# Value products of two steps in one block, in the cross attention of a two-layer decoder

## The edit

The value products of a step are no longer done in each step: in every even step TensorE does those of the two steps before last, at the end of the step. The scores go behind the first unit, and all units of a step stand beside the scores. There are four `pT` buffers instead of three; the fourth lies in the room of `khl`, whose last use (a store to DRAM) the fourth exponential waits for. The copy of `acc`, the denominators and the output products move one step later.

```diff
--- before.py
+++ after.py
@@ -116,7 +116,9 @@
 
     def add_batch(self, ctx):
         sb = lambda n, s, d=F32: ctx.enter_context(self.nc.sbuf_tensor(f"{n}{len(self.Kst)}", s, d))
-        self.khl.append(self.khl[0] if self.khl else sb("khl", [P, 2, S], F16))
+        if not self.khl:
+            self.split_room = sb("khl", [P, 2 * S + 2], F16)
+        self.khl.append(self.split_room[:, 0:2 * S].rearrange("p (t s) -> p t s", t=2))
         self.v9.append(sb("v9_", [P, KT, HEADS, HD + 1]))
         self.flat.append(sb("Kst", [P, NPAIR * S], F16))
         self.Kst.append(self.flat[-1][:, :].rearrange("p (pair s) -> p pair s", s=S))
@@ -698,7 +700,7 @@
 RING = 3
 WARM = KT + LAG + 1
 VLAG = 2
-PBUF = VLAG + 1
+PBUF = VLAG + 2
 
 
 def units_of(step):
@@ -733,9 +735,9 @@
         add(3 * KT + 2 * q, "STACK", 4 + q)
     for gr in range(GROUPS):
         add(KT * (gr + 1) + 1, "SHIFT", gr)
-        add(after_scores(gr, 3), "DEN", gr)
+        add(after_scores(gr, 4), "DEN", gr)
         if gr % 4 == 3:
-            add(after_scores(gr, 5), "OUT", gr // 4)
+            add(after_scores(gr, 6), "OUT", gr // 4)
     for j, item in enumerate(weight_items()):
         add(5 * KT + j, *item)
     for step, item in BESIDE:
@@ -781,7 +783,8 @@
         sb = lambda n, s, d=F32: ctx.enter_context(nc.sbuf_tensor(n, s, d))
         ps = lambda n, s, d=F32: ctx.enter_context(nc.psum_tensor(n, s, d))
         sem = lambda n: g.sem("x_" + n)
-        pT = [sb(f"pT{n}", [P, 2, KCH]) for n in range(PBUF)]
+        pT = [sb(f"pT{n}", [P, 2, KCH]) for n in range(PBUF - 1)]
+        pT.append(keys.split_room[:, 0:4 * KCH].bitcast(F32).rearrange("p (o n) -> p o n", o=2))
         mpart = [sb(f"mpart{n}", [P, 2, 4, 4]) for n in range(2)]
         emax, eres, zeros = sb("emax", [P, 2, 4]), sb("eres", [P, 2, 4]), sb("ezero", [P, 2, 4])
         accS, rinv = sb("accS", [P, 4, L]), sb("rinv", [P, L])
@@ -815,10 +818,11 @@
         def order(step):
 
             units = [("UNIT", u) for u in units_of(step)]
-            s, v = score_step(step), score_step(step - VLAG)
+            s = score_step(step)
+            vs = [v for v in (score_step(step - VLAG - 1), score_step(step - VLAG)) if v >= 0 and step % 2 == 0]
             scores = [("SCORES", s)] if s >= 0 else []
-            values = [("VALUES", v)] if v >= 0 else []
-            return scores + units[0:1] + values + units[1:2] + side.get(step, []) + units[2:]
+            values = [("VALUES", v) for v in vs]
+            return units[0:1] + scores + units[1:] + side.get(step, []) + values
 
 
         spare = [sT[n][:, o, :] for n in range(2) for o in range(2)]
@@ -1034,7 +1038,7 @@
                 nc.scalar.copy(g.identb[:, :], cm[:, C_ID, :]).then_inc(ready, 1)
                 late.decay_act(act)
                 for step in range(first, last):
-                    v = score_step(step - 2)
+                    v = score_step(step - VLAG - 1)
                     if v >= 0 and v % KT == KT - 1:
                         gr = v // KT
                         act.wait_ge(pv_mm, v + 1)
@@ -1044,6 +1048,8 @@
                     if s >= 0:
                         r = rows(s % KT)
                         need(act, pv_mm, s - PBUF + 1)
+                        if s == PBUF - 1:
+                            act.wait_ge(keys.k_written, 64)
                         act.wait_ge(score_mm, s + 1)
                         activation(pT[s % PBUF][0:r, :, :], sT[s % 2][0:r, :, :], ACT.Exp).then_inc(exp_done, 1)
                     for kind, n in side.get(step, []):
```

## The program it belongs to

```
q = layernorm((x_query @ Wq) by head, ln_g, ln_b) * SCALE
k, v = (x_context @ Wkv) by head
k = layernorm(k, ln_g, ln_b)
attn = softmax(einsum('bhqd,bhkd->bhqk', q, k), axis=-1)
out = einsum('bhqk,bhkd->bhqd', attn, v)
return out.reshape(B, Nq, H * D) @ Wp + bp
```

## Where the time went without the edit

| what | value |
| --- | --- |
| time before, median of 3 runs | 410.06 us (409.48 to 412.71) |
| profiled execution, its own time | 411.27 us |
| span of its slowest core | 409.4 us |
| TensorE busy (PE) | 357.8 us, 87% of the span |
| TensorE weight loads (PEld) | 170.3 us, 42% |
| VectorE busy (DVE) | 241.3 us, 59% |
| ScalarE busy (ACT) | 219.2 us, 54% |
| GpSimd busy (POOL) | 69.3 us, 17% |

### Profiler output for the unedited kernel

How to read it: one execution, slowest core, us unless ns; L and a number is a source line. 1 busy time by engine, 2 the same in 40 slices (tenths; PEclk the granted TensorE clock), 3 DMA queues, 4 the chain that set the end, 5 groups by cost and what they waited for, 6 DMA issues and landing times. The chain is left out here.

```text
span 409.4 us, 9567 instructions; the slowest of 8 cores (400.9 to 409.4 us)
## 1 busy us (share of the span) xinstructions
PE 357.8 (87%) x3068; PEld 170.3 (42%) x3068; DVE 241.3 (59%) x590; ACT 219.2 (54%) x358; POOL 69.3 (17%) x140
## 2 busy tenths in 40 slices
PE   0838987799999899999989999998998998998894
PEld 1317854335433333334433333435454544543342
DVE  0197774557798788888789799423738122422011
ACT  1344453533287688787677786795344246033344
POOL 4074000244000020000305124001001011200000
PEclk9997999879999999999999999999777579665577
DMA  7994222101222100000000000000000000000000
GB/s 204 264 323 142 101 105 107 73 2 25 94 106 108 77 2 2 2 1 2 2 2 2 2 2 2 2 2 0 2 0 2 1 2 1 2 0 2 0 1 27
DMA packets 6527, 18.36 MB, mean 45 GB/s; under 512 B 896, under 2 KB 3024, under 8 KB 6480
## 3 DMA queue, kind: packets, MB, share of 16 engines
q1 hardware_dynamic: 5984, 17.59, 12.9%
q10 hardware_dynamic: 496, 0.16, 0.2%
HBM read 15.84 MB, written 1.90 MB: 43 GB/s over the span
## 5 line engine op out<-in xcount | busy, mean ns | idle before, releaser
L1090 DVE TENSOR_REDUCE mpart<-ring 128x1 f32<-128x401 f32 x256 | 134.8, 570 | 28.2 <-PE ring L883 25.8
L1048 ACT ACTIVATE pT<-sT 128x1024 f32<-128x1024 f32 (+1 forms) x104 | 104.7, 1024 | 19.9 <-PE sT L899 18.3
L883 PE MATMUL ring<-Kst,Qu 64*128 64x401 f16 x256 | 77.1, 339 | 4.7 <-DVE mpart L1090 3.1
L914 PE MATMUL acc<-pT,v 128*9 128x256 f32 (+1 forms) x832 | 64.2, 381 | 0.0
L883 PEld LDWEIGHTS ring<-Kst,Qu 64*128 64x128 bf16 x256 | 22.7, 93 | 62.7 <-issue 57.5
L899 PE MATMUL sT<-Qs,Kst 64*128 64x256 bf16 (+1 forms) x416 | 46.1, 272 | 0.1
L1377 PE MATMUL lring<-l_masks,identb 128*128 128x128 bf16 x128 | 33.8, 264 | 0.0
L1659 DVE TENSOR_REDUCE c_nmax<-lring 128x2 f32<-128x256 f32 (+1 forms) x32 | 17.6, 556 | 26.0 <-PE lring L1377 25.6
L1374 PE MATMUL lring<-Qs,Kst 64*128 64x256 bf16 (+1 forms) x64 | 19.7, 308 | 6.6 <-ACT Qs L1548 6.6
L1556 ACT ACTIVATE Kst<-lring 128x512 f32<-128x512 f32 (+1 forms) x32 | 15.7, 490 | 18.0 <-PE lring L1377 17.8
L899 PEld LDWEIGHTS sT<-Qs,Kst 64*128 64x128 f16 (+1 forms) x416 | 17.4, 95 | 12.7 <-issue 8.9
(11 more groups left out here) (337 smaller groups left out, 491.8 us busy)
## 6 DMA issues: line engine op xcount, KB each, us to landing
Kst<-kscr SPq DMA_DIRECT2D x32, 200.1 KB
xnat<-in_x_rows_dram SPq DMA_DIRECT2D x4, 512.0 KB, 16.3
xcols<-in_x_cols_dram SPq DMA_DIRECT2D x4, 512.0 KB, 15.1
ctxT<-in_ctx_cols_dram SPq DMA_DIRECT2D x2, 800.5 KB, 10.9
kscr<-khl SPq DMA_DIRECT2D x4, 400.2 KB
cm<-in_const_mats_dram SPq DMA_DIRECT2D x1, 768.0 KB, 5.2
wt<-in_weights_dram SPq DMA_DIRECT2D x1, 576.0 KB, 14.4
wp<-in_wp_dram SPq DMA_DIRECT2D x2, 256.0 KB, 10.4
```

What stands on the lines that cost most here:

```text
L883: mm(bank("UNIT", n)[:, 0:UCOL], Qu[b][64 * o:64 * o + 64, 2 * q + i, P * half:P * half + P], keys.Kst[b][64 * o:64 * o + 64, 2 * q + i, 4 ...
L914: ins = mm(acc[32 * i:32 * i + HD + 1, 0:L], keys.v9[b][0:r, kt, 4 * q + i, :], pT[s % PBUF][0:r, i % 2, L * (i // 2):L * (i // 2) + L], s ...
L1048: activation(pT[s % PBUF][0:r, :, :], sT[s % 2][0:r, :, :], ACT.Exp).then_inc(exp_done, 1)
L1090: v.tensor_reduce(mpart[gr % 2][:, half, 2 * i + o, c:c + 1], bank("UNIT", n)[:, 0:UCOL], AX.X, ALU.max)\
```

## Forecast, written ahead of the run

VectorE's maximum reductions and TensorE were taken to limit each other in the cross attention. Of 11 to 16 us off TensorE, half, 7 us, was counted, against 2 us for late group ends less gains; forecast 403 us, range 395 to 411 us.

## Timing with the edit

The edit cost 4.2% of the run time.

The kernel became slower: 427.06 us (median of 5 runs, 425.77 to 430.51) against 411.62 us for the kernel before (5 runs, 409.48 to 412.97), a ratio of 1.042 with a 95% interval of 1.037 to 1.048. The profiled execution took 425.8 us, its slowest core 423.9 us. The ratio leaves out runs in which the cores of one half of the chip show a lower granted clock and end later than the others, as they did in the profiled execution after the change (median 421.5 us for cores 0 to 3, 416.9 us for cores 4 to 7).

What follows compares the result with a forecast made beforehand.

Steps and rivals of the forecast that it cites:

- The saving of every second block's entry and a little of its drain: TensorE's value blocks in the cross attention: 52 entries of 0.22 us disappear, 11 us, plus perhaps 5 us of drain.
- half of the saving, 7 us: Cross attention: half of TensorE's 11 to 16 us arrives, 7 us; VectorE gives at most 15.6 us, three banks feed it.
- The rival: Each double block empties three banks, VectorE starves 0.5 us more for 44 pairs; about 420 us; slower by over 1%: 0.15.
- the last value block of a group ends a step later in half of the groups: At group ends in the cross attention: a step's delay in half of the groups, costing some 0.7 us each.
- the last, unit-free steps gain something in return: Last steps without maximum products: a gain of no stated size, taken off the 2 us for late value blocks.
- one maximum product fewer than the average: Kernel before, value blocks 1.05 us apart: read as having one maximum product fewer between them than the average 2.46.

## Review

### Why the prediction was wrong

The main cause: the change lets five maximum products (units) stand between one block of value products and the next, and only three scratch banks feed VectorE. TensorE fills them, stands in front of the fourth and fifth unit with the value products behind them, then does the value products of two steps in one go (a double block), and VectorE runs dry. In the cross attention VectorE's idle time for units grew from 15.1 to 25.6 us on a core at full clock. TensorE was busy for 8.2 us less there but idle for 18.7 us more, 17 us of it in front of products into the three banks, and so from the first to the last score product that core needed 175.7 in place of 165.2 us, 10.5 us more. With 16 units in a group in place of 32, so that two or three stand between two blocks, the changed kernel needed 142.9 us for this stretch and the kernel before, with the same 16 units, 143.5 us; TensorE's waits in front of a unit for a bank went from 40 to one. That run takes work from VectorE too, and a fourth bank was not tried.

Point by point:

- The saving of every second block's entry and a little of its drain, put at 11 to 16 us of TensorE: right as a mechanism. A double block takes 0.98 us where two single ones take 0.55 us each, and one entry of 0.19 us falls away, so 0.31 us a pair, 16 us for 52 pairs (an estimate from one timeline each). Over the whole stretch TensorE was busy for 148.5 in place of 156.7 us. The Trainium skill, "TensorEngine Tiling (Array Packing)", section "Key Properties", says that a change of the tiling mode drains TensorE; the trace agrees, with 0.19 us of idle ahead of a block of value products and 0.43 us between its last weight load and the next unit's.
- That half of the saving, 7 us, would arrive because the three banks hold 1.5 us of reductions, about as long as a double block: this is the step that failed. It set the banks against the length of the block, as if they were full when it begins and TensorE otherwise free. When the last unit ahead of a double block goes out VectorE has about 1.33 us of reductions left, and the next unit's product can be read only 1.72 us later. And the banks also limit TensorE between the blocks: it needs five units in each pair, the first bank comes back only 1.14 us after the first unit went out, and so TensorE cannot run ahead. The saved time turns into waits of 0.47 us and 0.39 us in front of the fourth and fifth unit. The Trainium skill, "Trainium Kernel Development and Optimization", section "Best Practices", says that consistent bubbles can mean that SBUF or PSUM ran out; these two waits in a plain pair are such bubbles.
- That it is the banks' way there and back, and not just VectorE's speed: with the reductions cut to 200 columns in both kernels the changed one still took 415.5 us against 398.2 us, and a bank still came back only 0.93 us after the unit.
- The rival, that VectorE starves 0.5 us more for each of 44 pairs while the banks hold TensorE back, and the time becomes about 420 us: this was the mechanism that came true, and it had been given a small chance (0.15 for slower by over 1%). A plain pair takes 2.89 us with 0.39 us of idle, where VectorE needs 2.50 us. The measured 427.06 us lies above the rival's time too.
- That the last value block of a group ends a step later in half of the groups, 0.7 us each: measured as three waits of TensorE for the accumulator's copy, 2.1 us together, about the 2 us counted.
- That the last, unit-free steps gain something in return: they gained nothing. From the last unit to the last score product the core needed 24.9 us after (261.0 to 285.9) and 23.4 us before (249.9 to 273.3).
- The order of the work was not priced at all. With the new order and single blocks the kernel took 416.9 us, 1.1% slower, and the stretch 168.6 us: where TensorE waits at side work right ahead of the value products, no unit comes for up to 2.4 us. With the pairs in the old order it took 433.5 us, and a plain pair 2.89 us as well. Pairing is the larger part of the loss, and its place does not cure it.
- The prediction also read that one maximum product fewer than the average stands between the value blocks of the kernel before at 183.29 and 184.34 us; two stand there, against an average of 2.46. Its sum does not use this.

Not settled is the rest: the kernel lost 15.4 us, and 10.5 us of it is shown on cores at full clock. Ahead of the stretch and behind it the cores of the two profiled executions differ both ways (core 3: 2.1 and 4.5 us more; core 5: 1.7 and 2.1 us less). After the change cores 0 and 6 needed 179.8 and 180.8 us for the stretch, in which their clock fell below full speed. For core 0 (window, length, busy us by engine, then PEclk, DMA share, GB/s):

```profile
150.00:160.00 10.00, 8.15 (x72) 3.52 (x72) 6.44 (x13) 7.04 (x9) 0.00 (x0) 0.81 0.01 2
160.00:170.00 10.00, 8.65 (x88) 3.31 (x87) 6.83 (x14) 6.40 (x8) 0.73 (x1) 0.85 0.01 2
```

Four cores have a mean clock below 1.00 between 150 and 250 us after the change, one in the kernel before. That the new idle time of TensorE is what lowers the clock there is possible, but no run here separated it.

### What to carry to other kernels

Before work is gathered into longer blocks to save switches, count what the other engine gets between two blocks and in how many buffers: if more pieces are due than there are buffers, the maker can stand in front of the last ones with the block behind them, and the switch that was saved comes back as a wait on both sides. The time to compare is the whole round trip of a buffer, from the product's issue until the bank can be written again (here 1.14 us, for a reduction of 0.50 us). An interleaving that looks wasteful, a small block after every one or two pieces, can be what keeps a second engine fed.

### What was not expected of the hardware

Halving the columns of a reduction took only about a third off it (five in a row took 1.66 in place of 2.50 us), and 0.21 us off a bank's round trip (1.14 to 0.93 us); the 0.45 us from the unit to the start of its reduction stayed. And the granted clock of TensorE fell to 0.50 for some 10 us on core 3 in the run with the pairs in the old order (1.2 GHz in place of 2.4), behind a slice in which it was busy for 3.33 of 5 us, in a kernel that is otherwise at 1.00 through the cross attention up to there. Whether the small waits that the change adds brought this on is not shown.
